# A graph layer on one core: two cells a stripe kept instead of three, a fourth landing slot, loads issued at landing

## The edit

The kept band shrinks from three cells a stripe to two: the third cell becomes a far cell, summed by ScalarE with the other far ones and read again, 105 cells in the re-read instead of 91. The memory of the three third-cell buffers becomes a fourth slot from the start, where before it became one at the end of the first pass. A load is issued three pieces ahead instead of two, ahead of the sums of the piece that has just landed instead of behind them, and no longer waits for the sums of the piece two before. VectorE sums four columns of a left piece instead of five, and the kept cells' sums in one reduction a stripe. The re-read takes the stripes as 0, 13, 1, 12, 2, ... (14, 1, 13, 2, ... cells) instead of 0, 12, 11, ..., 1 (13, 1, 2, ..., 12 cells).

```diff
--- before.py
+++ after.py
@@ -37,14 +37,14 @@
     R = G // P
     C = G // Q
     CELL = N // B // NB
-    BAND = 2
+    BAND = 1
     MOST = 3
-    SLOTS = 3
-    AHEAD = 2
+    SLOTS = 4
+    AHEAD = 3
     HALVES = 2
     TURNS = 3
     BANKS = 5
-    DVE_C = 5
+    DVE_C = 4
     FIRST = 4
     JUNKS = 3
     XC = 4
@@ -52,7 +52,7 @@
     EPS = 1e-5
     CHAIN_X = 6
     FAR_ROWS = NB - 1 - BAND
-    AGAIN_ROWS = [0] + list(reversed(range(1, FAR_ROWS)))
+    AGAIN_ROWS = [k // 2 if k % 2 == 0 else FAR_ROWS - 1 - k // 2 for k in range(FAR_ROWS)]
 
     adj_v = adj.rearrange("(bb u r) (b j) -> u b r bb j", bb=B, u=NB, b=B)
     adj_far = adj.rearrange("(bb u r) (b j) -> u r bb b j", bb=B, u=NB, b=B)
@@ -96,9 +96,7 @@
             again[u].append(len(landing))
             landing.append(("again", u, v, n, 0, 0))
 
-
-    slot_of = [m % SLOTS for m in range(AGAIN)]
-    slot_of += [((AGAIN + k % (SLOTS + 1)) % SLOTS if k % (SLOTS + 1) < SLOTS else SLOTS) for k in range(len(landing) - AGAIN)]
+    slot_of = [m % SLOTS for m in range(len(landing))]
     before_in_slot, landed = [], []
     for m in range(len(landing)):
         earlier = [k for k in range(m) if slot_of[k] == slot_of[m]]
@@ -171,9 +169,6 @@
         acc = sb("acc", [D, FAR_ROWS, G])
         slot = [sb(f"slot{i}", [P, MOST * C * CELL]) for i in range(SLOTS)]
         near = [sb(f"near{i}", [P, C, 2 * CELL]) for i in range(2)]
-        thirds = sb("thirds", [P, 3 * C * CELL])
-        third = [thirds[:, i * C * CELL:(i + 1) * C * CELL].rearrange("p (c j) -> p c j", c=C) for i in range(3)]
-        slot.append(thirds)
         adjT = [sb(f"adjT{i}", [P, R // HALVES, G]) for i in range(TURNS)]
         junk = [sb(f"junk{i}", [P, MOST * CELL], mybir.dt.bfloat16) for i in range(JUNKS)]
         PIECES = max(len(left[u]) for u in range(NB)) + 2
@@ -207,9 +202,8 @@
 
         ld_w, ident_ok, few_ok, masks_ok, wT_ps, wT_ok = sem("ld_w"), sem("ident_ok"), sem("few_ok"), sem("masks_ok"), sem("wT_ps"), sem("wT_ok")
         ld_x = [sem(f"ld_x{i}") for i in range(XC)]
-        ld_slot = [sem(f"ld_slot{i}") for i in range(SLOTS + 1)]
+        ld_slot = [sem(f"ld_slot{i}") for i in range(SLOTS)]
         ld_near = [sem(f"ld_near{i}") for i in range(2)]
-        ld_third = [sem(f"ld_third{i}") for i in range(3)]
         stats_chain, stats_ok, var_ok, rstd_ok = sem("stats_chain"), sem("stats_ok"), sem("var_ok"), sem("rstd_ok")
         h_ok, hT_ps, hT_ok, sup_ps, sup_ok = sem("h_ok"), sem("hT_ps"), sem("hT_ok"), sem("sup_ps"), sem("sup_ok")
         act_freed, dve_freed = sem("act_freed"), sem("dve_freed")
@@ -237,9 +231,7 @@
 
         def kept(u, v):
 
-            if v <= u + 1:
-                return near[u % 2][:, :, (v - u) * CELL:(v - u + 1) * CELL]
-            return third[u % 3][:]
+            return near[u % 2][:, :, (v - u) * CELL:(v - u + 1) * CELL]
 
         def kept_cells(u):
             return min(BAND + 1, NB - u)
@@ -267,11 +259,8 @@
         def load_piece(queue, quarters, m):
 
             before = before_in_slot[m]
-            if AHEAD <= m < AGAIN + AHEAD:
-                queue.wait_ge(act_freed, by_act[m - AHEAD])
             if before is None:
-                if slot_of[m] == SLOTS:
-                    queue.wait_ge(t_done, transposed(column_at[NB - 1] + BAND))
+                pass
             elif landing[before][0] == "again":
                 kind, u, v, n = landing[before][:4]
                 queue.wait_ge(t_done, transposed(place[u, v + n - 1]))
@@ -291,12 +280,6 @@
             for b in quarters:
                 queue.dma_start(near[u % 2][b * Q:(b + 1) * Q, :, :n * CELL],
                                 adj_v[u, b, :, :, u * CELL:(u + n) * CELL]).then_inc(ld_near[u % 2], 16)
-            if u + BAND < NB:
-                if u >= 3:
-                    queue.wait_ge(t_done, transposed(place[u - 3, u - 1]))
-                for b in quarters:
-                    queue.dma_start(third[u % 3][b * Q:(b + 1) * Q, :, :],
-                                    adj_v[u, b, :, :, (u + 2) * CELL:(u + 3) * CELL]).then_inc(ld_third[u % 3], 16)
 
         def load_xin(queue, quarters, n):
             u = finals[n]
@@ -341,7 +324,8 @@
                     store(sp, (0, 1), stored)
                     stored += 1
                 load_piece(sp, (0, 1), m)
-                if slot_of[m] == SLOTS and before_in_slot[m] is None:
+                if m == AGAIN + SLOTS:
+                    sp.wait_ge(t_done, transposed(column_at[NB - 1] + BAND))
                     load_xin(sp, (0, 1), 0)
                     load_xin(sp, (0, 1), 1)
             while stored < NB:
@@ -499,12 +483,12 @@
             def far_sums(m):
                 u = landing[m][1]
                 act.wait_ge(ld_slot[slot_of[m]], landed[m])
+                next_piece(m)
                 for a in range(landing[m][3]):
                     at = landing[m][2] + a + (B if landing[m][4] > u + BAND + 1 else 0)
                     ins = nc.scalar.activation(far_block(m)[:, a, :], far_block(m)[:, a, :], ACT.Copy,
                                                accum_out=far_sum[u % 2][:, at:at + 1])
                 ins.then_inc(act_freed, 1)
-                next_piece(m)
 
             def late_sums(cells, u, k, before):
                 n = cells.shape[2]
@@ -573,7 +557,8 @@
                     store(act, (2, 3), stored)
                     stored += 1
                 load_piece(act, (2, 3), m)
-                if slot_of[m] == SLOTS and before_in_slot[m] is None:
+                if m == AGAIN + SLOTS:
+                    act.wait_ge(t_done, transposed(column_at[NB - 1] + BAND))
                     load_xin(act, (2, 3), 0)
                     load_xin(act, (2, 3), 1)
             while stored < NB:
@@ -670,14 +655,11 @@
                 n = min(2, NB - u)
                 dve.wait_ge(ld_near[u % 2], 16 * B * (u // 2 + 1))
                 ins = early_sums(near[u % 2][:, :, :n * CELL], u, len(left[u]), DVE_C)
-                if u + BAND < NB:
-                    dve.wait_ge(ld_third[u % 3], 16 * B * (u // 3 + 1))
-                    ins = early_sums(third[u % 3], u, len(left[u]) + 1, C)
                 ins.then_inc(dve_sums, 1)
 
             def fold_parts(u):
 
-                count = len(left[u]) + (2 if u + BAND < NB else 1)
+                count = len(left[u]) + 1
                 dve.wait_ge(act_sums, u + 1)
                 dve.wait_ge(dve_sums, u + 1)
                 nc.vector.tensor_reduce(folded[:], part[u % 2][:, :count, :].rearrange("p k c -> p c k"),
```

## The computation

```python
h = jnp.maximum(_layernorm(x, axis=-1), 0.0)        # x: 8192 x 128 float32
A_hat = adj + jnp.eye(8192)                          # adj: 8192 x 8192 float32, 256 MB
d_inv_sqrt = jnp.sum(A_hat, axis=1) ** (-0.5)
A_norm = d_inv_sqrt[:, None] * A_hat * d_inv_sqrt[None, :]
out = x + relu(A_norm @ (h @ W.T))
```

## The kernel as it stood

| | before |
|---|---|
| median of 3 runs | 1297.64 us (1297.23 to 1299.93) |
| profiled execution | 1299.58 us, its span 1297.8 us |
| granted TensorE clock, mean | 0.894 |
| TensorE busy | 987.8 us (76%) |
| VectorE busy | 842.5 us (65%) |
| ScalarE busy | 531.8 us (41%) |
| moved by DMA | 377.11 MB, mean 291 GB/s |

### Its profile

How to read it: one execution, slowest core, us unless ns; L and a number is a source line. 1 busy time by engine, 2 the same in 40 slices (tenths; PEclk the granted TensorE clock), 3 DMA queues, 4 the chain that set the end, 5 groups by cost and what they waited for, 6 DMA issues and landing times.

```text
span 1297.8 us, 8958 instructions
## 1 busy us (share of the span) xinstructions
PE 987.8 (76%) x2363; PEld 450.4 (35%) x2363; DVE 842.5 (65%) x958; ACT 531.8 (41%) x1596; POOL 52.6 (4%) x61
## 2 busy tenths in 40 slices
PE   1632334755767675678898999899999989999997
PEld 0531112322323232333343444344444434444443
DVE  5441342554646655676788888788877767777775
ACT  2875654753746537182646453654401100000000
POOL 3000000000000000000000000000000110000000
PEclk9866766877888988789898999999999999999999
DMA  9589999999999998999999999998969999999991
GB/s 307 224 291 335 365 325 338 340 323 292 323 323 295 338 267 265 274 274 287 268 312 272 297 252 250 291 304 256 272 165 312 302 326 320 324 340 299 331 318 27
DMA packets 289858, 377.11 MB, mean 291 GB/s; under 512 B 11152, under 2 KB 269328, under 8 KB 289808
## 3 DMA queue, kind: packets, MB, share of 16 engines
q1 hardware_dynamic: 144976, 188.31, 49.7%
q10 hardware_dynamic: 144832, 188.24, 48.1%
HBM read 372.31 MB, written 4.19 MB: 290 GB/s over the span
## 4 chain that ended last, share of the span: by engine, by line
PE 35%; DMA 29%; ACT 14%; ACTq 8%; issue 7%; DVE 5%; SPq 2%; POOLq 0%; POOL 0%; DVEq 0%
PE bank L460 34%; DMA slot<-in_adj_dram 27%; ACT junk L515 8%; ACTq L298 5%; ACT slot L504 5%; DVE adjT L663 4%; DMA thirds<-in_adj_dram 2%; ACTq L251 1%; ACTq L259 1%; ACT acc L490 1%; ACTq L292 1%; SPq L332 1%; DVE part L648 1%; SPq L251 1%; PE pre L443 0%
## 5 line engine op out<-in xcount | busy, mean ns | idle before, releaser
L460 PE MATMUL bank<-adjT,support 128*128 128x512 f32 x2048 | 942.5, 621 | 215.2 <-DVE adjT L663 215.2
L460 PEld LDWEIGHTS bank<-adjT,support 128*128 128x128 f32 x2048 | 403.3, 200 | 731.5 <-issue 725.2
L663 DVE STREAM_TRANSPOSE adjT<-slot 128x1024 f32<-128x1024 f32 x380 | 458.9, 1230 | 294.4 <-DMA slot<-in_adj_dram 204.9
L515 ACT ACTIVATE junk<-slot 128x384 bf16<-128x384 f32 (+2 forms) x495 | 233.4, 473 | 285.6 <-issue 128.0
L504 ACT ACTIVATE slot<-slot 128x6144 f32<-128x6144 f32 (+11 forms) x56 | 166.3, 2970 | 91.3 <-DMA slot<-in_adj_dram 54.1
L533 ACT ACTIVATE near<-near,dinv 128x128 f32<-128x128 f32 x64 | 20.2, 390 | 337.4 <-DVE adjT L663 140.2
L663 DVE STREAM_TRANSPOSE adjT<-near 128x1024 f32<-128x1024 f32 x62 | 76.6, 1239 | 34.0 <-PE bank L460 34.0
L663 DVE STREAM_TRANSPOSE adjT<-thirds 128x1024 f32<-128x1024 f32 x70 | 84.6, 1231 | 17.1 <-PE bank L460 11.2
L515 ACT ACTIVATION_READ_ACCUMULATOR junk<-slot 128x1 f32 x495 | 92.4, 187 | 0.0
L648 DVE TENSOR_REDUCE part<-slot 128x5 f32<-128x1920 f32 (+2 forms) x45 | 85.0, 1890 | 0.0
L515 ACT ACTIVATE junk<-near 128x256 bf16<-128x256 f32 (+1 forms) x176 | 69.3, 395 | 19.6 <-issue 13.3
(11 more groups left out here) (54 smaller groups left out, 174.3 us busy)
## 6 DMA issues: line engine op xcount, KB each, us to landing
slot<-in_adj_dram SPq DMA_DIRECT2D x100, 768.0 KB, 12.6
slot<-in_adj_dram ACTq DMA_DIRECT2D x100, 768.0 KB, 13.9
slot<-in_adj_dram SPq DMA_DIRECT2D x48, 512.0 KB, 10.3
slot<-in_adj_dram ACTq DMA_DIRECT2D x48, 512.0 KB, 11.5
near<-in_adj_dram SPq DMA_DIRECT2D x30, 512.0 KB, 14.4
near<-in_adj_dram ACTq DMA_DIRECT2D x30, 512.0 KB, 15.6
slot<-in_adj_dram ACTq DMA_DIRECT2D x8, 1536.0 KB, 11.4
slot<-in_adj_dram SPq DMA_DIRECT2D x8, 1536.0 KB, 10.2
```

Source lines behind the costliest of these rows:

```text
L460: ins = nc.tensor.matmul(bank[g % BANKS][:], support[:, v * R + t, :], adjT[at % TURNS][:, r, :], start=(n == first_of[g] and t == 0), sto ...
L515: nc.scalar.activation(junk[at % JUNKS][:, :n], cells[:, c, :], ACT.Copy, accum_out=part[u % 2][:, k, c:c + 1]).then_inc(junk_done, 1)
L663: nc.vector.transpose(adjT[at % TURNS][:].rearrange("p t (c i) -> p t c i", i=Q), half.rearrange("p c (t r) -> p t c r", r=Q)).then_inc(t_ ...
```

## On the chip

Change in run time: -3.9%.

The changed kernel takes 1247.38 us (median of 4 runs, 1243.41 to 1255.11) against 1298.79 us for the kernel before: a ratio of 0.961 (95% interval 0.956 to 0.966), 51 us faster. It moves more (391.80 MB against 377.11 MB), and in less time.

The account below looks back on a forecast made before the run. The prediction took loading to bound the first 700 us, and TensorE to be nearly full late in the first pass and in the re-read. Its terms, +48 -14 -29 -12 -20 = -27 us, gave 1270 us, range 1238 to 1306.

Parts of the forecast that it names:

- The re-read grows by 48 us: Re-read: 14 more cells of eight products, 3.44 us a cell on TensorE, with 14.7 MB loaded in parallel: +48 us.
- 20 us of waits at its start: Start of the re-read: the fourth slot no longer waits for the last column; of 20 and 12 us waits, -20 us.
- Four cells less while TensorE is the limit: Last four stripes of the first pass, where TensorE is the limit: four cells go, -14 us.
- From 400 to 700 us the loading rises from 280 to 310 GB/s: First pass, 84 MB: loads not held behind sums, a fourth slot and no 512-byte packets give -29 us.
- The same at the start and in the far sums: Start of the first pass, where ScalarE normalizes, and the far sums: the same lift of loading, -12 us.
- The other side: Middle stays at 280 GB/s because of small packets; only +48 -14 -20 remain, about 1311 us; chance of slower 0.17.

## Looking back

### Why the prediction had the direction right and about half of the gain

The main cause of the 51 us is the place of the load issues, together with room to use it. With ScalarE's issues put back behind its sums, two pieces ahead instead of three, and both queues held until the piece two before is summed, the changed kernel takes 1316.1 us instead of 1247.4, slower than the kernel before. Alone, on the kernel before, early issues (ahead of ScalarE's sums, and without that wait) give 31 us. A fourth slot with a third piece ahead gives 25 us more once the issues are early and two cells are kept (1244.7 us against 1269.4). With late issues, two pieces ahead, the fourth slot together with the new order of the re-read and the moved column is worth 8 us (1316.1 against 1324.3), all of it in the re-read. Keeping one cell less costs 26 us by itself; with early issues it costs 1 us (1269.4 against 1268.0), and it is what frees the memory of the fourth slot. The order of the re-read and the column moved from VectorE to ScalarE are worth nothing measurable: without them the changed kernel takes 1244.7 us.

The prediction was a sum of five terms, +48 -14 -29 -12 -20 = -27 us, for 1270 us; 1247 us was measured. The stages below run from the row sums of one stripe to those of another, each read from one profiled execution, so a few us between them carry no weight.

- *The re-read grows by 48 us, less 20 us of waits at its start.* Together +28; measured +26.6 (378.2 us against 351.6). The two parts fit less well than their sum. With two kept cells and the fourth slot still free only at the end of the first pass, the re-read took 390.2 us with late issues and 389.8 with early ones, 38 to 39 us more and not 48. With the slot there from the start it took 378.2 to 382.7, which gives back 7 to 12 us and not 20. Each part was about 10 us too large, so it is in part luck that the sum came out. The 48 us were the bare products; that the re-read grew by less would fit with idle time of TensorE that it had before (93.58 us busy in one of its stretches of 100) and took up, as it is 100.00 us busy in such a stretch after, but this is only argued.
- *Four cells less while TensorE is the limit: -14 us.* Measured -14.8 from stripe 11 to 15, and -14.6 where nothing but the number of kept cells changed. It is not only the four cells: with early issues and three slots they were worth 6 us there (236.3 against 242.5), and the fourth slot with the third piece ahead took off 14 more (222.1). From 700 to 800 us the loading ran at 282 GB/s with three slots and at 339 with four, TensorE 89 and 98 us busy.
- *From 400 to 700 us the loading rises from 280 to 310 GB/s: -29 us.* It rose to 312, and stripes 8 to 11 took 34 us less. The reason given was loads held behind sums, a missing slot and small packets, together. No part does it alone: early issues alone took 2 us off this stage and left the rate at 284 GB/s, keeping two cells alone took off 12 us, the two together 25. That the slot adds to it is not shown: with the slot, the third piece ahead and VectorE still summing five columns it is 24 us at 298 GB/s, with four columns 32 and 34 us at 306 and 312 GB/s. Whether the last 8 to 10 us are the moved column or the scatter of executions is open; the medians of the whole kernel with five and with four columns agree (1244.7 and 1244.9 us).
- *The same at the start and in the far sums: -12 us.* This term was mis-sized: up to the row sums of stripe 7 it measured -34 us. The prediction gave no rate for it. From 100 to 400 us the kernel before moved 332 GB/s at a DMA share of 1.01, which looks full and was not: after the change the same stretch ran at 348 GB/s at a share of 1.03, and the first 100 us, where ScalarE normalizes between its issues, rose from 275 to 346 GB/s. Most of it needs no third cell gone and no slot: early issues alone take the sums of stripe 7 from 452.8 to 424.3 us, 28 of the 34 us.
- *The other side, 1311 us if small packets and not waits set the rate in the middle.* A time near it came with the issues put back, 1316 us, but not by that path, as the small packets of the third cells were gone there. In the middle neither waits nor third cells set the rate alone: it was 284 GB/s with early issues and the third cells, 289 and 296 with late issues and without them, and 300 with early issues and without them. Of what the third cells took there, the packets are not told apart from their issues and products.

The evidence for the mis-sized term stood in the kernel before: its chain from 97 us on goes transfer, sum, issue, transfer (start us, us, what).

```profile
98.39 10.29 DMA slot<-in_adj_dram
...
108.73 5.20 issue
113.93 0.20 ACT slot L504
...
114.15 0.61 ACTq L251
...
127.48 13.04 DMA slot<-in_adj_dram
...
140.69 4.71 issue
145.40 0.20 ACT slot L504
...
145.62 10.69 DMA slot<-in_adj_dram
```

A piece is issued at 98.39 us, lands after 10.29 us, is summed for 5.4 us, and only then does the next issue go out: a loop of about 16 us, in which one piece more is in flight. In a loop of that kind the length of the sum is part of the loading time, though the DMA row of the profile page reads 9 in nearly every slice:

```profile
DMA  9589999999999998999999999998969999999991
GB/s 307 224 291 335 365 325 338 340 323 292 323 323 295 338 267 265 274 274 287 268 312 272 297 252 250 291 304 256 272 165 312 302 326 320 324 340 299 331 318 27
```

Where several sums follow each other before the next issue, the queues run dry; these are stretches of the kernel before (PE, PEld, DVE, ACT, POOL busy, clock, DMA share, GB/s):

```profile
505.00:515.00 10.00, 0.00 (x0) 0.00 (x0) 0.28 (x1) 8.27 (x18) 0.00 (x0) 0.66 0.41 135
515.00:525.00 10.00, 0.00 (x0) 0.00 (x0) 0.00 (x0) 1.86 (x2) 0.00 (x0) 0.50 1.04 289
```

In the first of them ScalarE is summing for 8.27 of 10 us; TensorE multiplies nothing in either stretch, its granted clock is 0.66 in the first and 0.50, the lower of its two levels (1.2 and 2.4 GHz), in the second, and the DMA share in the first is 0.41.

The Trainium skill's page "DMA: Bandwidth & Descriptors", section "Rules for kernel authors", advises to issue a DMA early, compute, and wait on its semaphore late. By that rule the runs agree: with each issue ahead of the sums, and without the wait for the sums of the piece two before, the kernel before took 31 us less.

After the change the chain puts 31% on ScalarE's work, which looks like the next limit. It is not shown to be one. With the old order of the re-read, moving one column of sixteen back to VectorE took ScalarE's busy time from 586.3 to 559.0 us and the kernel from 1244.9 to 1244.7 us, the same within its scatter. Part of what the sums gave back may have gone into ScalarE's own issues, whose median for the kept cells' loads was 3.4 us instead of 3.1; this is not shown.

What stays open: whether ScalarE's early issue or the dropped wait does more, as they were moved together. In ScalarE's program the dropped wait was always met when it was reached, since the issue stood behind those sums, so what it held was SyncE's half of each piece. Open too is how the 25 us divide between the fourth slot and the third piece ahead, and what three kept cells with four slots would take, which was not tried, since the change buys the slot with the third cell's memory.

### What to carry to other kernels

Look in the chain for an engine that sums a piece and then issues the next load: its compute time is then part of the loading time, even where the DMA share reads 1, and the issue belongs right behind the wait for the landed piece. Early issues and room for them help each other (early issues gave 31 us with three cells kept and 55 with two, and the fourth slot with a third piece ahead gave a further 25), so a buffer bought with more traffic can pay once the issues are early, and lose by itself. Size a gain in a loading-bound stretch against the rate that the kernel reaches elsewhere (365 GB/s in one slice of the kernel before), not against a busy share.

### What the runs showed of the hardware

A DMA share near 1 does not mean that no more goes through. The stretch from 100 to 400 us (PE, PEld, DVE, ACT, POOL busy, clock, DMA share, GB/s) before and after:

```profile
100.00:400.00 300.00, 155.83 (x307) 67.41 (x305) 131.26 (x152) 174.53 (x381) 6.04 (x6) 0.74 1.01 332
```

```profile
100.00:400.00 300.00, 168.93 (x334) 73.02 (x333) 125.25 (x157) 207.69 (x461) 6.04 (x6) 0.76 1.03 348
```

In the re-read of the kernel after, 322 GB/s stood at a share of 1.09. The Trainium skill's page "DMA: Bandwidth & Descriptors", section "Specifications", gives about 358 GB/s from HBM for a core; the mean of 348 GB/s from 100 to 400 us stays under it, but two slices of 31 us in the kernel after show 383 and 397 GB/s, so here it is no ceiling for such a stretch.

The issue instruction itself can take microseconds, and how many depends on what is issued around it. The rows are the kept cells' load, min/median/max ns of one issue; first the changed kernel with the issues put back, then the changed kernel:

```profile
L283 ACTq DMA_DIRECT2D near<-in_adj_dram x32: 590/982/6482, 64.5 to 900.8; - x32
```

```profile
L281 ACTq DMA_DIRECT2D near<-in_adj_dram x32: 589/3002/8467, 45.3 to 814.8; - x32
```

The same 32 issues take 3.0 us in the median instead of 1.0, and ScalarE does nothing else in that time. Issuing early is not what lengthens them by itself: on the kernel before, early issues alone left the median at 0.9 us. And there, with late issues, the third cell's issues right behind them already took 3.0 us:

```profile
L298 ACTq DMA_DIRECT2D thirds<-in_adj_dram x28: 643/3024/7349, 66.3 to 792.7; - x28
```

What holds them is not shown by the trace. That they wait for room in a queue would fit, and is only argued.
